# Reordered instruction streams on four engines of an attention and mixture-of-experts layer

### What is the reference?

```python
x = x + xattn(layernorm(x), ctx, ctx, mask, w_q, b_q, ..., w_o, b_o)
x = x + ffn(layernorm(x), router_weight, e_bias, gate_w, up_w, down_w, ...)

# xattn, 16 heads
scores = einsum('bhtd,bhsd->bhts', qh, kh) / sqrt(8) + mask
out = softmax(scores) @ vh, heads joined, @ w_o.T + b_o

# ffn: routing (top 2 of 4 groups, then top 4 of 16 experts)
scores = sigmoid(x @ router_weight.T); sc = scores + e_bias
tw = 2.5 * scores[tidx] / sum(scores[tidx])
h = silu(x @ gate_w[e].T) * (x @ up_w[e].T)          # all experts
routed = sum over e of combine[t, e] * (h @ down_w[e].T)
shared = silu(x @ sh_gate.T) * (x @ sh_up.T) @ sh_down.T
```

### What does the change do?

No instruction is added or taken away: 1171 instructions are issued in another order. On GpSimd `low_weights(0)` moves behind `shift(7)`, `shift(14)` ahead of `low_weights(2)`, and `half_bias` from the front to behind it. On TensorE the second key projection goes between the two turns of the normed tiles, `project_v` ahead of `project_q(3)`, and the two turns and the projection of the attention output of tile 0 come earlier among the `turn` calls; `gate_up(7)` and `gate_up(8)` go ahead of `turn_hidden(4)`. On ScalarE `high_weights(0)` to `high_weights(3)` come later among the other calls and `high_weights(4)` earlier, and `values`, `keep_o_t` and `early_exps(15)` come earlier. On VectorE tile 0's routing comes in one piece ahead of its `hidden` calls, `weigh_hidden(1)` goes ahead of `hidden(2)`, `over_sums` comes earlier, and the last scalar steps of tile 0's routing go to the end.

```diff
@@ gpsimd @@
...
-half_bias()
 add_bias()
...
 shift(2)
-low_weights(0)
 shift(3)
...
 shift(7)
+low_weights(0)
 shift(9)
...
 shift(13)
+shift(14)
 low_weights(2)
-shift(14)
+half_bias()
 rsqrt2(0)
...
@@ tensor @@
...
 turn_xn(0)
+project_k(1)
 turn_xn(1)
-project_k(1)
 project_q(0)
...
 first_scores(1, range(2, 4))
+project_v()
 project_q(3)
-project_v()
 turn(0)
...
 turn(8)
+turn_o(1)
 turn(9)
-turn_o(1)
+turn_back(0)
 turn(10)
-turn_back(0)
 turn(11)
+project_o(0)
 turn(12)
-project_o(0)
 turn(13)
...
 turn_hidden(3)
+gate_up(7)
+gate_up(8)
 turn_hidden(4)
 project_down(2)
-gate_up(7)
-gate_up(8)
 turn_hidden(5)
...
@@ scalar @@
...
 lay_wk(0)
-lay_wk(1)
 lay_wq(0)
...
 high_of_k(0)
+lay_wk(1)
 keep_xn(1)
...
 early_exps(0)
+values()
+high_of_q(3)
+keep_prob(0)
 high_weights(0)
-high_of_q(3)
-high_weights(1)
-keep_prob(0)
-values()
 early_exps(4)
...
 keep_prob(3)
-high_weights(2)
+high_weights(1)
 keep_prob(4)
...
 keep_prob(7)
-high_weights(3)
+high_weights(2)
 early_exps(12)
 keep_o(1)
+high_weights(3)
 keep_prob(8)
 keep_prob(9)
+keep_o_t(0)
 keep_prob(10)
-keep_o_t(0)
 keep_prob(11)
+early_exps(15)
 keep_prob(12)
-early_exps(15)
 keep_prob(13)
...
 silu(0)
+high_weights(4)
 silu(1)
-high_weights(4)
+keep_o_t(1)
 silu(2)
-keep_o_t(1)
 keep_hidden(0)
+silu(3)
 keep_hidden(1)
-silu(3)
 keep_x2(1)
...
@@ vector @@
...
 maxima(12)
+over_sums(0)
 maxima(13)
-over_sums(0)
+over_sums(1)
 maxima(14)
-over_sums(1)
 maxima(15)
...
 variance2(0, 1)
+variance2(0, 2)
 centre2(0)
-variance2(0, 2)
 low_x2(0)
 half_rstd(0)
+over_sums(2)
 routing(0, 0)
...
 routing(0, 2)
-over_sums(2)
 routing(0, 3)
...
 routing(0, 6)
-hidden(0)
 routing(0, 7)
 routing(0, 8)
+routing(0, 9)
 over_sums(3)
-routing(0, 9)
+hidden(0)
+hidden(1)
+weigh_hidden(1)
 routing(0, 10)
-hidden(1)
 hidden(2)
-weigh_hidden(1)
 residual(1)
...
 routing(1, 4)
-routing(0, 11)
+hidden(6)
 routing(1, 5)
 routing(1, 6)
-hidden(6)
 routing(1, 7)
-routing(0, 12)
+hidden(7)
 routing(1, 8)
-hidden(7)
 routing(1, 9)
...
 hidden(8)
+routing(1, 10)
+routing(1, 11)
 weigh_up(9)
 add_shared(1)
-routing(1, 10)
 gated_up(9)
-routing(1, 11)
+routing(0, 11)
+routing(0, 12)
+routing(1, 12)
 result(0)
-routing(1, 12)
 result(1)
...
```

### What does the profiler show before the change?

How to read it: one execution, slowest core, us unless ns; L and a number is a source line. 1 busy time by engine, 2 the same in 40 slices (tenths; PEclk the granted TensorE clock), 3 DMA queues, 4 the chain that set the end, 5 groups by cost and what they waited for, 6 DMA issues and landing times.

```text
span 46.6 us, 1171 instructions; the slowest of 8 cores (45.9 to 46.6 us)
## 1 busy us (share of the span) xinstructions
PE 41.7 (89%) x381; PEld 32.7 (70%) x381; DVE 32.4 (70%) x170; ACT 32.5 (70%) x78; POOL 24.4 (52%) x38
## 2 busy tenths in 40 slices
PE   2999979999999799999998999998899999999800
PEld 1334549776959578878768798874589888899700
DVE  1403954799979959979971821899998999994020
ACT  0561944908998999999879989999457648385000
POOL 3940410700799999799999795003939000560000
PEclk9999999999999999999999999999999999999999
DMA  0087679998930000000000000000000000000102
GB/s 0 0 282 193 45 170 245 237 249 329 380 135 16 0 14 0 0 0 0 0 0 0 14 0 0 7 0 0 0 0 0 14 0 0 0 0 0 56 0 63
DMA packets 1478, 2.85 MB, mean 61 GB/s; under 512 B 176, under 2 KB 960, under 8 KB 1472
## 3 DMA queue, kind: packets, MB, share of 16 engines
q1 hardware_dynamic: 1296, 2.57, 19.9%
q10 hardware_dynamic: 176, 0.20, 1.2%
HBM read 2.65 MB, written 0.13 MB: 60 GB/s over the span
## 4 chain that ended last, share of the span: by engine, by line
PE 52%; DVE 14%; POOL 10%; ACT 8%; DMA 8%; issue 3%; DVEq 0%
PE ps_e L476 13%; DMA x_in<-x 8%; POOL sco L315 7%; PE ps_o L497 7%; PE ps_e L575 5%; DVE sco L920 5%; PE ps_c L593 4%; PE ps_o L593 4%; PE ps_s L554 3%; PE ps_s L558 3%; PE ps_s L555 3%; ACT L773 3%; PE ps_s L457 2%; ACT prob L723 2%; POOL rstd L309 2%
## 5 line engine op out<-in xcount | busy, mean ns | idle before, releaser
L315 POOL TENSOR_TENSOR sco<-sco,mx 128x512 f32<-128x512 f32 x11 | 11.2, 1037 | 3.0 <-DVE mx L920 3.0
L476 PE MATMUL ps_e<-ident,sco 128*128 128x128 f32 x64 | 9.1, 278 | 0.6 <-POOL sco L315 0.3
L476 PEld LDWEIGHTS ps_e<-ident,sco 128*128 128x128 f32 x64 | 6.9, 141 | 1.9 <-issue 0.9
L340 POOL TENSOR_TENSOR gate_up_low<-gate_up_t,gate_up_high 128x512 fp32r<-128x512 f32 (+1 forms) x5 | 5.9, 1182 | 3.6 <-ACT gate_up_high L747 3.6
L723 ACT ACTIVATE prob<-ps_e 128x512 f32<-128x512 f32 x11 | 6.3, 595 | 0.4 <-PE ps_e L476 0.3
L920 DVE CUSTOM_DVE_ANT_0 sco<-ps_s,mid_sb 128x256 f32<-128x256 f32 x16 | 5.8, 419 | 0.8 <-PE ps_s L457 0.8
L920 DVE CUSTOM_DVE_ANT_0 sco<-ps_s,mask_in 128x256 f32<-128x256 f32 x16 | 5.7, 420 | 0.3 <-PE ps_s L457 0.3
L760 ACT ACTIVATE g_act<-ps_s,rstd 128x256 f32<-128x256 f32 (+1 forms) x10 | 4.5, 454 | 1.8 <-PE ps_s L558 1.7
L382 PE MATMUL ps_s<-zeros 128*128 128x512 bf16 (+1 forms) x12 | 4.4, 561 | 0.9 <-POOL zeros L291 0.9
L348 POOL TENSOR_TENSOR hid_w<-hid,e_w 128x256 f32<-128x256 f32 x4 | 2.8, 721 | 4.0 <-DVE e_w L1033 3.9
L497 PE MATMUL ps_o<-prob,v_ext 128*32 128x128 f32 x128 | 4.8, 276 | 0.0
(11 more groups left out here) (132 smaller groups left out, 90.6 us busy)
## 6 DMA issues: line engine op xcount, KB each, us to landing
gate_up_t<-w_gate_up SPq DMA_DIRECT2D x1, 768.0 KB, 10.6
down_t<-w_down SPq DMA_DIRECT2D x1, 576.0 KB, 11.5
gate_up_t<-w_gate_up SPq DMA_DIRECT2D x1, 392.0 KB, 8.7
mid_sb<-middle SPq DMA_DIRECT2D x1, 328.5 KB, 6.1
front_sb<-front ACTq DMA_DIRECT2D x1, 192.0 KB, 3.7
x_in<-x SPq DMA_DIRECT2D x1, 128.0 KB, 3.5
mask_in<-mask SPq DMA_DIRECT2D x1, 128.0 KB, 3.4
out<-y_sb SPq DMA_DIRECT2D x2, 64.0 KB, 1.6
```

The lines of the kernel that those rows point to most:

```text
L315: nc.gpsimd.tensor_tensor(sco[:, u, at], sco[:, u, at], mx[:, u, at].unsqueeze(2).to_broadcast([P, len(heads), S]), ALU.subtract).then_inc ...
L340: nc.gpsimd.tensor_tensor(gate_up_low[:, cols], gate_up_t[:, cols], gate_up_high[:, cols].bitcast(f32), ALU.subtract).then_inc(weights_low, 1)
L476: last = nc.tensor.transpose(ps_e[u % 2][:, at:at + P], sco[:, u, n, k * P:(k + 1) * P], ident[:])
```

### How long did it take before?

| | |
|---|---|
| time, median of 3 runs | 48.45 us (48.37 to 48.55) |
| time of the profiled execution | 48.37 us, span 46.6 us (other cores 45.9 to 46.5) |
| TensorE (PE) busy | 41.7 us, 89% |
| VectorE (DVE) busy | 32.4 us, 70% |
| ScalarE (ACT) busy | 32.5 us, 70% |
| GpSimd (POOL) busy | 24.4 us, 52% |
| chain that ended last | PE 52%, DVE 14%, POOL 10%, ACT 8%, DMA 8%, issue 3% |
| granted TensorE clock | full speed in every slice |

### What did the forecast say?

TensorE was taken to bound the kernel, busy 41.7 of 46.6 us, so only idle gaps could be won. Gains of 0.1 and 0.3 us, taken with some loss as about 0.35 us, gave 48.1 us, range 47.65 to 48.65.

### What happened to the run time?

Run time went down by 0.55%.

The changed kernel takes 48.23 us (48.04 to 48.33, 6 runs) against 48.48 us before (48.26 to 49.16, 6 runs). The ratio, taken without the one run of 49.16 us, is 0.9945, with a 95% interval of 0.9922 to 0.9968: faster by 0.55%, or about 0.25 us. The instructions are as many as before (1171) and ScalarE's and GpSimd's busy times nearly the same (32.5 and 24.3 us); TensorE's reads 42.2 us instead of 41.7, and VectorE's 33.2 us instead of 32.4. The granted TensorE clock was 0.995 to 1.000 on every core of both profiled executions.

The account below looks back on a forecast made before the run.

Parts of the forecast that it names:

- larger term: Second TensorE gap, 0.25 us at 33.79 us: weighting stage 1 ahead of stage 2's product on VectorE; expert stages 0.3 us earlier.
- The turn of unit 3: TensorE gap of 0.30 us before 15.74 us, waiting for GpSimd's shift; ScalarE's copy limits the gain to about 0.1 us.
- ScalarE between 20 and 29 us: Fourth weight conversion pushes the next ScalarE copy by about 0.4 us; earlier tile 0 output absorbs it, counted as zero.
- The start of the expert stages: Wait at 33.79 us for stage 1's weighted hidden tile: VectorE's order frees about 0.35 us; stages start 0.3 us earlier.
- the weight conversion between the two SiLUs: On ScalarE in the expert stages: a conversion of 0.61 us, said to take back some of the gain.
- From the start of the stages to the end: Expert stages to the kernel's end: the 0.3 us won at their start was expected to carry through.
- the last weighted product: At 41.54 us, expected to move with the expert stages' 0.3 us, since tile 1's routing loses two small steps.
- Tile 1's attention output: Another 0.2 us wait for it in the expert stages was said to shrink as its normalisation comes earlier.
- The slower case: ScalarE does not absorb the 0.4 us, so router's tanh and all behind come later: 48.75 us; chance of slower 0.16.

### Why the forecast held in size and failed in its steps

The main cause of the gain: two reorders that belong together, because they keep VectorE's instructions with two SBUF inputs largely out of the 1.28 us in which GpSimd computes the last low half of the weights. From the first score product of the second attention pass (the reference product) to the end of VectorE's last instruction, the kernel before takes 31.41 us. With VectorE's new tile 0 order alone it takes 31.79 us, with ScalarE's new order of the last weight conversion and the SiLUs alone 31.82 us, and with both, and nothing else of the change, 31.23 to 31.24 us on seven of eight cores. The whole change takes 31.24 us. All its other reorders add up to nothing in this stretch, and to about 0.03 us ahead of it. The measured time fell by 0.25 us (ratio 0.9945, 0.9922 to 0.9968), against 0.35 us forecast. That the size fits is in part luck. The forecast range, 47.65 to 48.65 us, also holds the time of the kernel before. And the forecast rested its larger term on VectorE's order, which alone makes the stretch 0.38 us longer, and counted as a loss the move on ScalarE that turns this into a gain.

- **The turn of unit 3: a gain of 0.1 us was forecast, less than 0.02 us came.** The forecast took ScalarE's copy of unit 1 to free the bank about 0.1 us before GpSimd's shift released the turn. The copy did end 0.1 us before the shift (15.58 and 15.68 us in the kernel before), but the turn started only 0.06 us behind the shift then, and starts 0.14 us behind the copy now: 2.54 us behind the reference product instead of 2.55, with 0.28 us idle before it. Moving the low half of the first weights has an effect, though: with GpSimd's order alone put back in the changed kernel the turn comes after 2.64 us and the stretch is 31.33 us, because ScalarE now converts the first weights later. The move pays for what another part of the change would cost.
- **ScalarE between 20 and 29 us: a push of 0.4 us was forecast, and its absorption.** ScalarE's copy behind the fourth weight conversion is pushed by 0.21 us, and the first gate and up product comes 0.04 us later, so it is absorbed.
- **The start of the expert stages: forecast 0.3 us earlier, measured 0.36 us at the first down projection, by a mechanism of which the forecast had half.** The forecast credited only VectorE's order (weighting ahead of the next product) and booked the weight conversion between the two SiLUs as a cost. That was the wrong step. VectorE's order does start the weighting of stage 1 0.36 us earlier, as forecast (0.35 us), but alone it starts it 0.40 us earlier and ends it no earlier. The conversion's place is half of the cause: GpSimd's low half follows it, and VectorE's weighting, whose two inputs both lie in SBUF, does not get through while that low half runs. It ended 0.28 us behind GpSimd's 1.28 us instruction in the kernel before (33.73 us), after the change (33.24 us) and with the VectorE order alone (33.47 us, where it lasted 1.11 us). In the changed kernel with ScalarE's old order put back it lasted 1.10 us; with the low half then held back until the weighting was done, it lasted 0.42 us, and the first down projection came 0.40 us earlier. The Trainium skill, "SBUF — State Buffer", section "Who interferes with whom", says that a VectorE instruction with two SBUF inputs contends with a GpSimd instruction that reads SBUF; the traces agree (1.10 us beside it, 0.42 us without). The products of the gated halves, which read one input from PSUM, kept their 0.41 us beside the same GpSimd instruction.
- **Why neither half pays alone.** With the old conversion the early weighting is held up and lasts 1.11 us, and it holds the next product and tile 1's residual behind it. With the new conversion but VectorE's old order, the low half starts early enough to hit the routing step that makes the experts' weights, also an instruction with two SBUF inputs: it takes 0.84 us instead of 0.16 us and ends 0.03 us behind the low half. The two products behind it start later by that, and the weighting, free of the overlap at 0.42 us, starts at 33.6 to 33.7 us instead of 33.03. (A later SiLU would have held the second product to within 0.1 us of the same moment; no run separates the two.) With both, the routing step starts 0.13 us before the low half and takes 0.17 us, and only the end of the weighting still meets it.
- **From the start of the stages to the end: the forecast carried its 0.3 us through, but half was lost.** Of 0.36 us, 0.20 us is left at the turn of tile 1's centred `x1` and 0.17 us at the end; the last weighted product, forecast to move with the rest, starts 0.14 us earlier. TensorE reaches that turn earlier and finds the centring only 0.08 us earlier behind the reference product (34.51 us before, 34.50 us after); its weight load waits 0.34 us for it. Tile 1's attention output, from which that chain starts, was forecast to come about 0.2 us sooner and came 0.07 us sooner (turn at 32.17 us in both traces, with reference products at 13.18 and 13.25 us). This limit is read from the traces; no run moved it by itself.
- **The slower case** that the forecast named, ScalarE not absorbing the pushed copies, did not occur. The real risk was elsewhere: either of the two reorders without the other makes the stretch 0.4 us longer.

### What carries over to other kernels?

When VectorE and GpSimd both work in SBUF, look where VectorE's instructions lie relative to GpSimd's long ones: the profile counts a blocked instruction as busy, so the sign is a duration above that of its equals (0.70 or 1.11 us where others take 0.42 us, or 0.85 us for a small step that takes 0.17 us), not an idle gap. A new order on one engine should be tested together with the orders of the engines that feed it, since halves of a good order can each lose more than the whole wins. To find where a gain of half a per cent goes, measure between two events inside the trace on every core, not by whole times.

### What did the runs show of the hardware that was not expected?

The same long durations are not only seen on instructions with two SBUF tensors as inputs. In the changed kernel the centring of tile 0's `x1` (L977, one SBUF tensor and a scalar) took 0.81 us, from 25.85 to 26.66 us, and ended 0.09 us behind GpSimd's low half (25.31 to 26.57 us); its equal for tile 1 took 0.29 us. So the attention output of tile 0 that came 0.6 us earlier was given back there. It cost nothing here, since TensorE was busy until 27 us. In the nine traces of the kernels here the instruction takes 0.75 to 0.90 us in all five kernels in which a GpSimd instruction that reads SBUF started 0.36 us or more before it and still ran for 0.67 us or more, and then ends 0.08 to 0.09 us behind that one; it takes 0.28 to 0.29 us in the four kernels where GpSimd's instruction ended within its first 0.15 us. No run moved this overlap by itself.

GpSimd's own weighting of a stage (L348) is longer too beside VectorE's: it took 0.80 us in the kernel before, where it started at 33.40 us inside VectorE's weighting (33.03 to 33.73 us), and 0.61 us in the changed kernel, where it started at 33.80 us, behind it. This was not isolated either.

From the reference product on, distances between events repeat to about 0.04 us over the eight cores of an execution, with one exception (one core lost 0.17 us ahead of the turn of unit 3, in the run with the two reorders alone). Ahead of it some cores take up to 0.55 us more from the start of the normalisation, and whole spans spread by 0.7 to 1.1 us with the arrival of the loads.
